# A layer loop in another order: values next to scores, the output projection behind the next first scores

**Profile.** The page is one execution under the profiler, slowest core; times in us unless marked ns, Lnnn a source line. Parts: engine busy times, 40 slices in busy tenths (PEclk is TensorE's granted clock), DMA queues, the critical chain, the costliest instruction groups (busy, mean ns, idle before and its releaser), DMA issues.

```text
span 1890.4 us, 85184 instructions
## 1 busy us (share of the span) xinstructions
PE 1728.1 (91%) x33584; PEld 1372.1 (73%) x33584; DVE 1614.8 (85%) x3868; ACT 1389.9 (74%) x3701; POOL 1331.2 (70%) x1226
## 2 busy tenths in 40 slices
PE   5888789999999998899998899998999998899997
PEld 3555468877777887777877678786787877778776
DVE  6887789999589998699996799996799995899985
ACT  4788668777578876687885788786678776777865
POOL 3444578888388887488885688884788883888872
PEclk9999889999999999999999999999999999999999
DMA  5000021111121111211111211110211110211111
GB/s 132 6 6 4 4 74 36 45 34 36 27 77 35 34 45 25 68 39 43 34 34 36 69 36 36 43 34 24 81 36 34 42 38 24 70 46 34 34 36 49
DMA packets 59088, 77.47 MB, mean 41 GB/s; under 512 B 16608, under 2 KB 31674, under 8 KB 57914
## 3 DMA queue, kind: packets, MB, share of 16 engines
q1 hardware_dynamic: 58938, 75.36, 15.2%
HBM read 22.63 MB, written 1.05 MB: 13 GB/s over the span
## 4 chain that ended last, share of the span: by engine, by line
PE 59%; DVE 13%; POOL 10%; issue 8%; ACT 8%; SPq 1%; DMA 0%; POOLq 0%; DVEq 0%; ACTq 0%
PE y_ps L524 9%; PE s_ps L476 8%; PE proj_ps L455 7%; PE tr_ps L465 6%; POOL qk L1520 5%; PE pv_ps L506 5%; PE proj_ps L457 4%; PE proj_ps L456 4%; ACT square L819 4%; DVE by_cos L1092 3%; PE s_ps L699 3%; DVE by_sin L1092 3%; DVE sumsq L1104 3%; PE y_ps L516 2%; POOL p_sb L1537 2%
## 5 line engine op out<-in xcount | busy, mean ns | idle before, releaser
L1513 POOL TENSOR_TENSOR qk<-by_cos,by_sin 128x512 f32<-128x512 f32 x388 | 498.4, 1285 | 199.3 <-DVE by_sin L1092 198.3
L1520 POOL TENSOR_TENSOR qk<-qk,inv_norm 128x512 f32<-128x512 f32 x388 | 404.3, 1043 | 83.0 <-ACT inv_norm L825 68.4
L819 ACT ACTIVATE square<-proj_ps 128x512 f32<-128x512 f32 x364 | 217.7, 598 | 109.7 <-PE proj_ps L457 92.6
L455 PE MATMUL proj_ps<-w_hi,x_hi 128*128 128x512 f32 x546 | 268.4, 492 | 22.8 <-DVE by_sin L1092 20.1
L1092 DVE TENSOR_TENSOR by_cos<-proj_ps,tab 128x512 f32<-128x512 f32 x364 | 249.7, 686 | 34.9 <-ACT square L819 32.9
L465 PE MATMUL tr_ps<-ident,qk 128*128 128x128 f32 x1544 | 238.7, 277 | 40.4 <-POOL qk L1520 25.8
L1104 DVE TENSOR_REDUCE sumsq<-square 128x8 f32<-128x512 f32 x388 | 262.1, 675 | 0.0
L465 PEld LDWEIGHTS tr_ps<-ident,qk 128*128 128x128 f32 x1544 | 181.0, 142 | 110.7 <-POOL qk L1520 79.2
L1092 DVE TENSOR_TENSOR by_sin<-proj_ps,tab 128x512 f32<-128x512 f32 x364 | 247.5, 680 | 0.0
L1526 POOL TENSOR_TENSOR s_sb<-s_sb,row_max 128x512 f32<-128x512 f32 x192 | 205.1, 1068 | 32.0 <-DVE row_max L1123 31.1
L457 PE MATMUL proj_ps<-w_hi,x_lo 128*128 128x512 f32 x546 | 217.5, 398 | 0.0
(11 more groups left out here) (173 smaller groups left out, 4101.0 us busy)
## 6 DMA issues: line engine op xcount, KB each, us to landing
arena<-v SPq DMA_DIRECT2D x388, 130.0 KB, 2.4
w_raw<-in_L_ffn_Wqkv SPq DMA_DIRECT2D x7, 1536.0 KB, 6.8
wo<-in_L_ffn_Wo SPq DMA_DIRECT2D x7, 512.0 KB, 4.0
w_raw<-in_L_ffn_W SPq DMA_DIRECT2D x7, 341.0 KB, 6.2
c_in<-in_ctx SPq DMA_DIRECT2D x16, 64.0 KB, 1.8
xn<-in_fside_BxS SPq DMA_DIRECT2D x1, 1024.0 KB, 6.4
out<-z SPq DMA_DIRECT2D x4, 256.0 KB, 3.0
w<-in_L_ffn_W SPq DMA_DIRECT2D x12, 64.0 KB
```

The costliest lines, as they stand in the source:

```text
L455: pe.matmul(ps[:], x_hi[:], w_hi[:, col], start=True, stop=False)
L819: act.activation(square[:, c % 2, :], ps[QK_AT[c] % 2][:], ACT.Square).then_inc(squared, 1)
L1513: pool.tensor_tensor(heads(qk[:, c, :]), heads(by_cos[:, c % 2, :]), heads(by_sin[:, c % 2, :])[:, :, ::-1, :], ALU.add).then_inc(qk_added, 1)
L1520: pool.tensor_tensor(ap, ap, inv_norm[:, c, :].unsqueeze(2).to_broadcast([128, 8, DH]), ALU.mult).then_inc(qk_ready, 1)
```

**Old kernel.**

- median of 3 runs: 1895.82 us (1892.23 to 1895.89)
- the profiled execution: span: 1890.4 us; of its own time no more is known than the range of the three runs
- busy VectorE, ScalarE, GpSimd: 85%, 74%, 70% of the span
- granted TensorE clock in the layers: 9 tenths or more in every slice
- squaring one chunk on ScalarE (L819), mean: 598 ns
- copying a 128x512 tile from PSUM on ScalarE (L853), mean: 595 ns
- output projection of a sequence, start to the next instruction's start: 1.79 us (976.63 to 978.42)
- chain that ended last: TensorE, VectorE, GpSimd, issue, ScalarE: 59%, 13%, 10%, 8%, 8%

**Reference program.**

```python
for i in range(DEPTH):                       # DEPTH = 6
    x = attn_layer(shift_tokens(x), Wqkv[i], q_scale[i], k_scale[i], Wo[i]) + x
    x = ffn_layer(shift_tokens(x), ln_g[i], ln_b[i], W1[i], b1[i], W2[i], b2[i]) + x

def attn_layer(x, Wqkv, qs, ksc, Wo):
    q, k, v = split(x @ Wqkv)                # 16 heads of 64
    q, k = l2norm(q) * qs, l2norm(k) * ksc
    q = q * cos * scale + rotate_half(q) * sin * scale
    k = k * cos / scale + rotate_half(k) * sin / scale
    out = local_attention(q, k, v)           # windows of 32 tokens, each sees itself and the one before
    return out.reshape(b, n, 1024) @ Wo
```

**Change tried.** The order of the calls changes on TensorE, ScalarE, VectorE and GpSimd; no function is changed. On TensorE `values(T - 1, ..., 1)` and `scores(T, par, 1)` stand next to each other, `out_project` moves from the end of a slot to behind the first scores of the next, and so does the transpose of the third chunk. The other engines' lists are reordered beside it.

```diff
@@ -705,48 +705,50 @@
         if first:
             pe.wait_ge(z_ready, L * NF + (NB - NF))
         scores(T, par, 0)
+        if behind >= 2:
+            out_project(T - 2, L)
+        if not first:
+            qk_transpose(T, 2, after_x=front_on)
         if front_on:
             project(T + 1, 0)
+        if behind >= 2:
+            shift_state(T - 2, tile_of(z, n - 2, D // 2))
+        if first:
+            qk_transpose(T, 2)
         if behind >= 1:
             p_transpose(T - 1, 1)
         if front_on:
             project(T + 1, 1)
-        if first:
-            qk_transpose(T, 2)
         qk_transpose(T, 3)
-        if behind >= 2:
-            shift_state(T - 2, tile_of(z, n - 2, D // 2))
         if behind >= 1:
             values(T - 1, 1 - par, 1)
+        scores(T, par, 1)
         if front_on:
             project(T + 1, 2)
+        if not front_on:
+            f_transpose(0, tr_ps)
+        if front_on:
+            project(T + 1, 3)
         if behind >= 1:
             att_transpose(T - 1, 0)
-        scores(T, par, 1)
-        if not front_on:
-            f_transpose(0, tr_ps)
-        if front_on:
-            project(T + 1, 3)
+        if front_on:
             qk_transpose(T + 1, 0)
+            project(T + 1, 4)
+        p_transpose(T, 0)
         if behind >= 1:
             att_transpose(T - 1, 1)
-        p_transpose(T, 0)
-        if front_on:
-            project(T + 1, 4)
+        if front_on:
+            project(T + 1, 5)
             qk_transpose(T + 1, 1)
-            project(T + 1, 5)
         values(T, par, 0)
         if front_on and not last_front:
             x_transpose(T + 2)
-        if behind >= 1:
-            out_project(T - 1, L)
-        if front_on:
-            qk_transpose(T + 1, 2, after_x=not last_front)
 
     layer_slots(pe.Fori, L, slot)
 
 
     T, n = L * NB + NB, NB
+    out_project(T - 2, L)
     p_transpose(T - 1, 1)
     f_up(0, 0)
     shift_state(T - 2, tile_of(z, n - 2, D // 2))
@@ -983,29 +985,28 @@
             square_chunk(T + 1, 0)
         if behind >= 1:
             p_out(T - 1, 1)
-        if front_on:
-            square_chunk(T + 1, 1)
         if first:
             qk_out(T, par, 2)
+        if front_on:
+            square_chunk(T + 1, 1)
         qk_out(T, par, 3)
+        exps(T, 0)
         if front_on:
             norms(T + 1, 0)
+            v_out(T + 1, 1 - par, 0)
+            square_chunk(T + 1, 2)
+        if not front_on:
+            f_out(0, tr_ps)
         if behind >= 1:
             att_out(T - 1, 0)
         if front_on:
-            v_out(T + 1, 1 - par, 0)
-        exps(T, 0)
-        if not front_on:
-            f_out(0, tr_ps)
-        if front_on:
-            square_chunk(T + 1, 2)
             norms(T + 1, 1)
             qk_out(T + 1, 1 - par, 0)
+        p_out(T, 0)
         if behind >= 1:
             att_out(T - 1, 1)
         if behind >= 2:
             ln_std(T - 2, par)
-        p_out(T, 0)
         if front_on:
             qk_out(T + 1, 1 - par, 1)
             square_chunk(T + 1, 3)
@@ -1366,63 +1367,64 @@
 
     def slot(T, n, par, first=False, behind=2, front_on=True, last_front=False):
         if first:
-
             dve.wait_ge(ld_w1, L * 16)
             dve.tensor_copy(w1_hi[:], w1_raw[:]).then_inc(w1_hi_done, 1)
             dve.tensor_scalar(param[:], params[:, bass.ds(L - 1, 1), :].rearrange("p a b -> p (a b)"), 1.0, None,
                               ALU.mult).then_inc(param_ready, 1)
+        mask(T, 0)
         if behind >= 2:
             add_out(T - 2, n - 2)
-        mask(T, 0)
-        row_maxima(T, 0)
         if not front_on:
             dve.wait_ge(ld_w, L * 16 + 16)
             w_round(0, L + 1)
+        row_maxima(T, 0)
+        if behind >= 2:
+            ln_stats(T - 2, n - 2, par)
         if front_on:
             times_cos(T + 1, 0, L - 1)
+        if not front_on:
+            w_round(1, L + 1)
+        if front_on:
             sum_squares(T + 1, 0)
             times_sin(T + 1, 0, L - 1)
+        if behind >= 2:
+            dve.wait_ge(stat_done, T - 1)
+        if front_on:
             clamp_norm(T + 1, 0)
-        if behind >= 2:
-            ln_stats(T - 2, n - 2, par)
-        if front_on:
             times_cos(T + 1, 1, L - 1)
             times_sin(T + 1, 1, L - 1)
             sum_squares(T + 1, 1)
         if behind >= 1:
             sums_inverse(T - 1, 1)
-        if behind >= 2:
-            dve.wait_ge(stat_done, T - 1)
+        mask(T, 1)
+        if front_on:
+            clamp_norm(T + 1, 1)
         if behind >= 1:
             normalise(T - 1, 1)
-        if behind >= 2:
-            ln_variance(T - 2, par)
-        if front_on:
-            clamp_norm(T + 1, 1)
-        mask(T, 1)
-        if not front_on:
-            w_round(1, L + 1)
         if front_on:
             times_cos(T + 1, 2, L - 1)
             times_sin(T + 1, 2, L - 1)
         row_maxima(T, 1)
+        if behind >= 2:
+            ln_variance(T - 2, par)
+        if front_on:
+            sum_squares(T + 1, 2)
         if not front_on:
             w_round(2, L + 1)
-        if front_on:
-            sum_squares(T + 1, 2)
         if front_on and not last_front:
             stage(T + 2, n + 2, L * 4 + 12)
         if front_on:
             clamp_norm(T + 1, 2)
         if behind >= 2:
             ln_apply(T - 2, n - 2, par)
+        sums_inverse(T, 0)
         if front_on:
             times_cos(T + 1, 3, L - 1)
+            times_sin(T + 1, 3, L - 1)
             sum_squares(T + 1, 3)
-            times_sin(T + 1, 3, L - 1)
+        normalise(T, 0)
+        if front_on:
             clamp_norm(T + 1, 3)
-        sums_inverse(T, 0)
-        normalise(T, 0)
 
     layer_slots(dve.Fori, L, slot)
 
@@ -1602,23 +1604,24 @@
         if not first:
             scale_rotated(T, 3)
         center(T, 0)
+        if front_on:
+            add_rotated(T + 1, 0)
         if not front_on:
             w_rest(0, L * 3 + 1)
         if front_on:
-            add_rotated(T + 1, 0)
             scale_rotated(T + 1, 0)
             add_rotated(T + 1, 1)
             scale_rotated(T + 1, 1)
             add_rotated(T + 1, 2)
         center(T, 1)
-        if not front_on:
-            w_rest(1, L * 3 + 2)
         if front_on:
             scale_rotated(T + 1, 2)
         if front_on and not last_front:
             split_x(T + 2)
         if front_on:
             add_rotated(T + 1, 3)
+        if not front_on:
+            w_rest(1, L * 3 + 2)
 
     layer_slots(pool.Fori, L, slot)
 
```

More of the change, by code:

```diff
@@ L713, in slot @@
                         project(T + 1, 1)
-                    if first:
-                        qk_transpose(T, 2)
                     qk_transpose(T, 3)
-                    if behind >= 2:
-                        shift_state(T - 2, tile_of(z, n - 2, D // 2))
                     if behind >= 1:
                         values(T - 1, 1 - par, 1)
+                    scores(T, par, 1)
                     if front_on:
                         project(T + 1, 2)
-                    if behind >= 1:
-                        att_transpose(T - 1, 0)
-                    scores(T, par, 1)
                     if not front_on:
@@ L729, in slot @@
                         project(T + 1, 3)
+                    if behind >= 1:
+                        att_transpose(T - 1, 0)
+                    if front_on:
                         qk_transpose(T + 1, 0)
+                        project(T + 1, 4)
+                    p_transpose(T, 0)
                     if behind >= 1:
                         att_transpose(T - 1, 1)
-                    p_transpose(T, 0)
                     if front_on:
-                        project(T + 1, 4)
+                        project(T + 1, 5)
                         qk_transpose(T + 1, 1)
-                        project(T + 1, 5)
                     values(T, par, 0)
@@ L985, in slot @@
                         p_out(T - 1, 1)
+                    if first:
+                        qk_out(T, par, 2)
                     if front_on:
                         square_chunk(T + 1, 1)
-                    if first:
-                        qk_out(T, par, 2)
                     qk_out(T, par, 3)
+                    exps(T, 0)
                     if front_on:
                         norms(T + 1, 0)
+                        v_out(T + 1, 1 - par, 0)
+                        square_chunk(T + 1, 2)
+                    if not front_on:
+                        f_out(0, tr_ps)
                     if behind >= 1:
@@ L1388, in slot @@
                     if front_on:
+                        times_cos(T + 1, 0, L - 1)
+                    if not front_on:
+                        w_round(1, L + 1)
+                    if front_on:
+                        sum_squares(T + 1, 0)
+                        times_sin(T + 1, 0, L - 1)
+                    if behind >= 2:
+                        dve.wait_ge(stat_done, T - 1)
+                    if front_on:
```

(1 more changed line is left out.)

**Forecast.** TensorE was taken to bound the kernel inside the six layers. From 1895.8 us, 14 for adjacent blocks and 2 for fewer waits were subtracted: about 1880 us, 8 times in 10 between 1861 and 1901 us.

**Effect.** Run time went up by 1.0%.

The changed kernel takes 1913.77 us (median of 4 runs, 1909.52 to 1916.84) against 1894.32 us for the kernel before (median of 4, 1892.23 to 1895.89). The ratio is 1.0103, 95% interval 1.0081 to 1.0124: 1% slower, where 1880 us had been forecast. The first fence is the page's busy time of each engine in the changed kernel.

The account below looks back on a forecast made before the run.

Parts of the forecast that it names:

- TensorE bounds the layers: Inside the six layers: TensorE busy 91% of the span against VectorE's 85%, so shortening its list shortens the kernel.
- Values and second scores next to each other: TensorE, 90 slots: one entry and exit of small-tile work saved per slot, 0.13 to 0.17 us each, 12 to 15 us.
- The output projection behind the first scores: TensorE: switch count kept, 1.8 us filled while third chunk's scaling ends; a few us off 21.5 us of waits.
- The strongest way to the other side: Second scores wait for last keys from PSUM, 0.4 us in 90 slots, 36 us: about 1918 us; slower given 0.24.
- The orders of the other engines: ScalarE, VectorE, GpSimd lists: no term of their own; only some saved waits expected to come back as waits elsewhere.

**Why the prediction was wrong.**

The main cause of the 1% is the supply of instructions to TensorE. The change takes the output projection, 16 slow matmuls of about 1.9 us together, from between the values and the next first scores; 64 values matmuls, one transpose and 64 scores matmuls then follow one another, and TensorE stands idle with no semaphore to wait for: 35.6 us ahead of and inside the scores, against 2.5 us before. The long stops stand in the middle of a block, in code that runs for the first time, and all 19 of them end 2.3 to 2.9 us after a 16 KB packet of instructions began to arrive. Put back alone, the output projection brings the kernel from 1913.8 to 1884.7 us. Writing four more slots of each layer's loop out as code of their own, in the same order, costs the changed kernel 28.8 us and the kernel before nothing (ratio 0.9996), although each of the two then fetches 170 instruction packets instead of 108.

- *TensorE bounds the layers.* Right: a slot of the loop became shorter as soon as TensorE's list did, and the losses are TensorE's stops.
- *Values and second scores next to each other save one change from full-size matmuls to small ones and back, 0.13 to 0.17 us, in each of 90 slots.* The size is right inside the loop: with everything else equal a slot there takes 14.21 us with a projection between the blocks and 14.07 us without. That the 90 slots are alike is wrong. In the slots written out ahead of and behind the loop, and in its first turn, the 128 small matmuls in a row end in stops of up to 1.9 us. With one of the next sequence's projections put between the two blocks and nothing else changed, the changed kernel became 9.7 us faster (1904.1 us). With the output projection ahead of the first scores, blocks together and blocks apart take the same time, 1884.67 and 1884.65 us: what the loop wins is lost in the stops.
- *The output projection behind the first scores keeps the count of switches and fills 1.8 us for the third chunk, a few us won.* This is the step that failed, in sign: instead of a few us won, this move cost 29.1 us, which came back when the output projection alone was put back. It was judged by what it fills behind the scores and not by what it leaves ahead of them. The wait for the scaled chunks did fall, from 25.8 to 19.6 us, but it falls further, to 12.2 us, with the projection put back.
- *The strongest way to the other side: the second scores wait for the last keys, 0.4 us in each of 90 slots, 36 us.* That wait exists, but grew only from 3.7 to 8.4 us, in 11 slots. The loss came from another side, and the sum had no term for the supply of instructions. The trace of the kernel before had four small stops of this kind inside scores, 2.5 us together.
- *The orders of the other engines have no term in the sum; only waits that might come back are allowed for.* They are worth more than that. With both TensorE moves undone, the rest of the reordering makes the kernel 11 us faster than the one before: the wait for a projection bank fell from 17.4 to 5.4 us and that of the values behind their probabilities, 12.9 us, went, while 14.3 us came in behind VectorE's late normalised values at the ends of the layers. That this kernel, at 1884.65 us, comes near the forecast of 1880 us is luck: the forecast had its gain from the blocks that touch, which stand apart in it, and not from the other orders.

What is not closed: of the 22.5 us between the two profiled spans, 18.4 us lie in the layers; the other 4.1 us lie before the first scores (243.15 and 247.25 us). That part of the program is unchanged. Over the seven profiles it took 242.7 to 243.3 us in five, where the mean granted clock was 0.95, and 246.0 and 247.3 us in the two where it was 0.93 and 0.92, so it is put down to the clock of the single execution. The stops inside the scores are shown to hang on code met for the first time, on fast blocks in a row and on the arrival of an instruction packet. What fills the 2.2 to 2.9 us from a packet's start to the engine's next matmul is open, since the packet itself takes 0.9 to 1.8 us. Open too is what TensorE does in the 0.36 us behind a turn of the loop, where no packet arrives.

**What to carry to other kernels.**

Ahead of a block of very short instructions leave something slow on the same engine, above all right behind a turn of a loop and in code that runs once; two fast blocks next to each other save their switch only where the code has run before. An order that was worked out on the loop's body has to be looked at in the slots written out around it too: here the four slots outside the loop and its first turn took back more than the ten slots of the later turns had won. Idle time before an instruction that the profile puts down to "issue" is a cost with a cause of its own; compare it by group between two kernels before adding up waits, and look for instruction packets just ahead of its end.

**What the runs showed of the hardware.**

TensorE can run dry in the middle of a block of matmuls, and the instruction packet that ends the stop is seen in the DMA queues: 92 stops in seven profiles, each ending 2.2 to 2.9 us after a packet's start. After some of the stops the granted clock was 0.5 for the next few microseconds (268.9 to 272.1 us of the changed kernel), and a projection took 1.45 us instead of 0.79.

Instruction packets are fetched where code is new, and not where a loop turns. The next fence has the changed kernel's DMA queues (packets, MB, share of 16 engines) from 330 to 450 us, inside the loop of the first layer:

```profile
q1 hardware_dynamic: 2560, 4.26, 14.4%
```

No instruction packet stands beside that line; from 480 to 600 us, where the last slot, the feed-forward network and the next layer's first slots run, the same view has

```profile
q1 hardware_dynamic: 3308, 5.29, 15.3%
q8 instruction: 12, 0.20, 0.7%
```

On the page of the kernel before, this queue moved 108 packets of 1.77 MB together, 16.4 KB each. The Trainium skill, "Advanced Engine Details and Errata", section "ISA Cache", gives cache lines of 16 KB, which are 256 instructions, and 128 KB of such cache on TensorE. The packets agree with the size of a line, and the quiet loop with a body that stays in the cache. That 128 small matmuls with their weight loads would use up one whole line in about 1.5 us is an estimate from that page and the 0.75 us of a block; it is less than the 2.2 to 2.9 us measured from a packet's start to the end of a stop.

One entry to and exit from 64x32 tiles is worth 0.14 us here (a slot of 14.21 against 14.07 us). The Trainium skill, "TensorEngine Tiling (Array Packing)", section "Key Properties", says that changing the tiling mode drains TensorE; the trace agrees that a change has a price.

The turn of the loop costs about 0.36 us where only one transpose stands between the fast blocks on either side of it (30 stops of 0.34 to 0.40 us), and nothing that the profile shows where an output projection stands there. The Trainium skill, "Advanced Engine Details and Errata", section "Control Flow Timing", gives about 108 ns for a compare-and-branch; the stops measured here are about three times that.
